# Low parts of a GRU's gate weights written by GpSimd and an accumulating DMA instead of VectorE

## The diff under test

The low parts of the six gate weights are no longer subtracted by VectorE from the staged copy. GpSimd writes minus the high part where the low part is wanted, and then issues a DMA that reads the weights from memory once more and adds them onto it. GpSimd does this for the six slices in order, ahead of its DMA that sums the gate biases. The first gate product waits for the six DMAs (`wd`), and chi, which lies over the first staging places, waits for the high parts (`wh`) alone. The staged copy is still loaded, for ScalarE's cast.

```diff
@@ -841,8 +840,6 @@
                 for k in range(3, NT // 2 + 1):
                     low_msg(0, k)
-                for n in first_gate_weights:
-                    weights_low(n)
                 nodes_late(last_sums)
@@ -1259,6 +1258,14 @@
+        def weights_low(n):
+
+            src, _place, hi, lo = WTS[n]
+            pool.wait_ge(wh, n + 1)
+            nc.gpsimd.tensor_scalar(lo, hi.bitcast(F32), -1.0, None, ALU.mult).then_inc(wn, 1)
+            pool.wait_ge(wn, n - NM + 1)
+            pool.dma_start(lo, src.bitcast(F32R), accum_op=ALU.add).then_inc(wd, 16)
+
@@ -1267,6 +1274,8 @@
         def late():
+            for n in range(NM, NW):
+                weights_low(n)
             pool.wait_ge(gb, 32)
             pool.dma_start(gate_b[:, 0:2 * D], t["b_hh"][:, 0:2 * D], accum_op=ALU.add).then_inc(bs, 16)
@@ -1336,7 +1345,7 @@
             if first(b):
-                act.wait_ge(wo, NM + DC)
+                act.wait_ge(wh, NM + DC)
@@ -1554,8 +1563,6 @@
                 if first(b) and n == 7:
                     v.wait_ge(bs, 16)
-                if first(b) and n in GATE_AT:
-                    weights_low(GATE_AT[n])
@@ -1665,7 +1672,7 @@
             if first(g_b) and g_k == 0:
-                pe.wait_ge(wo, NW)
+                pe.wait_ge(wd, 16 * (NW - NM))
```

More of the change, by code:

```diff
@@ L552, in _ @@
             def _(v):
-                (nodes_early, square_s, operands, low_msg, mask, weights_low, first_gate_weights,
-                 nodes_late) = nodes_vector(v)
+                (nodes_early, square_s, operands, low_msg, mask, nodes_late) = nodes_vector(v)
                 links = [0]
@@ L1079, in nodes_stage @@
     wo = m.sem("n_weights_lo")
+    wn = m.sem("n_gate_weights_minus_hi")
+    wd = m.sem("n_gate_weights_lo_by_dma")
     bs = m.sem("n_biases_summed_by_dma")
@@ L1592, in late @@
             norm(B - 1, NT - 1)
-        return early, square_s, operands, low_msg, mask, weights_low, FIRST_GATE, late
+        return early, square_s, operands, low_msg, mask, late
     def tensor(pe):
```

## What the kernel has to compute

```python
x_in = jnp.concatenate([x_conv, x_nmp], axis=-1)
gi = x_in @ w_ih.T + b_ih           # w_ih is (768, 512)
gh = x @ w_hh.T + b_hh              # w_hh is (768, 256)
r = jax.nn.sigmoid(gi_r + gh_r)
z = jax.nn.sigmoid(gi_z + gh_z)
nn_ = jnp.tanh(gi_n + r * gh_n)
return (1.0 - z) * nn_ + z * x      # followed by residual and layer norm
```

## Where the time went without the edit

| | before |
|---|---|
| median of 3 runs | 383.23 us (381.79 to 384.33) |
| the profiled execution's own time | 384.66 us |
| its span (slowest core; all cores 376.2 to 382.8) | 382.8 us |
| TensorE busy | 345.7 us, 90% |
| VectorE busy | 295.8 us, 77% |
| ScalarE busy | 145.7 us, 38% |
| GpSimd busy | 35.4 us, 9% |
| TensorE busy in 195 to 205 and 205 to 215 us | 8.21 and 9.40 us |
| VectorE busy in the same | 9.53 and 9.28 us |
| GpSimd busy in the same | 0.04 and 0.86 us |
| share of the DMA engines busy in the same | 0.71 and 0.63 |
| granted TensorE clock in the same | 1.00 and 1.00 |

### Profiler output for the unedited kernel

The page is one execution under the profiler, slowest core; times in us unless marked ns, Lnnn a source line. Parts: engine busy times, 40 slices in busy tenths (PEclk is TensorE's granted clock), DMA queues, the critical chain, the costliest instruction groups (busy, mean ns, idle before and its releaser), DMA issues.

```text
span 382.8 us, 4510 instructions; the slowest of 8 cores (376.2 to 382.8 us)
## 1 busy us (share of the span) xinstructions
PE 345.7 (90%) x1565; PEld 260.2 (68%) x1565; DVE 295.8 (77%) x535; ACT 145.7 (38%) x245; POOL 35.4 (9%) x57
## 2 busy tenths in 40 slices
PE   2999956978999999779997999998999999999992
PEld 0365755756888877448864686786787777778882
DVE  1418658898987798899999775897767777886885
ACT  1276835263337223420465534216223432331211
POOL 0123000000113002000000000000000000000343
PEclk9999968896999899969999999999899999999998
DMA  7999970000078606404556412102212221010110
GB/s 203 268 306 297 321 171 2 0 0 0 29 115 145 126 1 94 70 2 142 187 164 174 131 40 72 41 15 83 69 44 81 84 82 57 15 41 27 44 42 27
DMA packets 23247, 36.49 MB, mean 95 GB/s; under 512 B 2328, under 2 KB 15064, under 8 KB 23224
## 3 DMA queue, kind: packets, MB, share of 16 engines
q1 hardware_dynamic: 19080, 30.62, 26.8%
q0 software_dynamic: 3856, 5.51, 9.0%
q10 hardware_dynamic: 288, 0.08, 0.1%
HBM read 26.76 MB, written 4.19 MB: 81 GB/s over the span
## 4 chain that ended last, share of the span: by engine, by line
PE 59%; DVE 25%; issue 8%; ACT 4%; DMA 2%; POOL 0%; POOLq 0%; DVEq 0%; SPq 0%; ACTq 0%
PE f_pY L83 38%; PE f_pT L83 6%; DVE Dlo L632 4%; PE f_pH L83 3%; PE f_pY L907 3%; DVE Alo L1472 3%; PE f_pY L927 2%; PE f_pH L1635 2%; ACT E L1321 2%; DMA w<-in_l_w 2%; PE f_pY L917 1%; PE f_pT L1614 1%; PE f_pY L936 1%; DVE y L733 1%; DVE rz L1494 1%
## 5 line engine op out<-in xcount | busy, mean ns | idle before, releaser
L83 PE MATMUL f_pY<-Dhi,whi 128*128 128x512 f32 x140 | 59.9, 428 | 8.4 <-DVE wlo L657 4.0
L83 PE MATMUL f_pY<-Dlo,whi 128*128 128x512 f32 x140 | 59.0, 421 | 0.0
L83 PE MATMUL f_pY<-Dhi,wlo 128*128 128x512 f32 x140 | 58.4, 417 | 0.0
L83 PEld LDWEIGHTS f_pY<-Dhi,whi 128*128 128x128 f32 x140 | 28.7, 205 | 18.5 <-issue 5.8
L1466 DVE TENSOR_TENSOR E<-E,adj 128x512 f32<-128x512 f32 x32 | 22.2, 694 | 22.4 <-ACT E L1321 22.3
L466 ACT CAST Dhi<-Dt 128x1036 fp32r<-128x1036 f32 x18 | 18.2, 1056 | 48.9 <-DVE Dt L689 20.5
L83 PEld LDWEIGHTS f_pY<-Dhi,wlo 128*128 128x128 f32 x140 | 28.8, 205 | 7.0
L83 PEld LDWEIGHTS f_pY<-Dlo,whi 128*128 128x128 f32 x140 | 28.8, 205 | 6.5
L1357 ACT ACTIVATE th<-rz 128x512 f32<-128x512 f32 x16 | 10.1, 632 | 56.5 <-DVE rz L1494 56.5
L83 PE MATMUL f_pY<-Ahi,msgh 128*128 128x512 f32 x64 | 26.6, 416 | 4.4 <-DVE Alo L1472 4.4
L632 DVE TENSOR_TENSOR Dlo<-Dt,Dhi 128x1036 fp32r<-128x1036 f32 x18 | 21.4, 1233 | 6.7 <-ACT Dhi L466 6.7
(11 more groups left out here) (235 smaller groups left out, 808.2 us busy)
## 6 DMA issues: line engine op xcount, KB each, us to landing
adj<-in_adjT SPq DMA_DIRECT2D x32, 256.0 KB, 2.9
w<-in_l_w SPq DMA_DIRECT2D x10, 512.0 KB, 11.9
even<-in_conv_w SPq DMA_DIRECT2D x2, 1152.0 KB, 19.8
x<-in_x SPq DMA_DIRECT2D x4, 512.0 KB, 18.8
odd<-in_conv_w SPq DMA_DIRECT2D x2, 1024.0 KB, 20.9
y<-xlo POOLq DMA_DIRECT2D x4, 512.0 KB, 6.6
n_x<-x_scratch SPq DMA_DIRECT2D x16, 128.0 KB, 2.3
out<-outt SPq DMA_DIRECT2D x16, 128.0 KB, 1.9
```

Of the source, the lines that this page charges most:

```text
L83: last = nc.tensor.matmul(out, a, b, start=start and k == 0, stop=stop and k == len(steps) - 1)
```

## Timing with the edit

Slower: a run takes 2.4% more time than it did.

The kernel with the change took 394.73 us (median of 4 runs, 394.25 to 395.88), the kernel before 383.15 us. The ratio is 1.0241, 95% interval 1.0196 to 1.0286: slower by 2.4%, 9.2 us by the ratio. The medians, each of the slowest core, lie further apart, 11.6 us or 3.0%; the ratio is close to that of the mean spans of the cores in the profiled executions, 388.8 against 379.4 us (1.025). Ratios leave out executions in which one die ran clearly longer at a lower clock. The profiled execution of the changed kernel took 394.71 us, with spans of 383.5 to 392.9 us over the cores.

What follows compares the result with a forecast made beforehand. The prediction took TensorE and VectorE to alternate as the limit at 192 to 218 us, with TensorE the chain from the gates to the end. Its sum was 383.2 - 2.0 + 4.0 = 385.2 us, range 382.2 to 388.6.

Steps and rivals of the forecast that it cites:

- TensorE and VectorE alternate as the limit: At 192 to 218 us, VectorE nearly full and TensorE waiting for Alo; from 213.84 us TensorE is full.
- TensorE's 2.4 us of idle time: TensorE idle at 195 to 215 us, the most it could gain from 5.8 us taken off VectorE.
- the delay of the first gate: Gates begin about 2 us later than before; TensorE is the chain to the end, so this reaches the end.
- VectorE's relief: Six subtractions off VectorE before the gate: 2.0 us gained, last high part ready near 207.4 instead of 209.4 us.
- The tail: From last high part to last low part: 207.4 + 1.5 + 0.3 + 5.6 = 214.8, with shared queues 215.8 us.
- The handover: Semaphores between GpSimd's negation and the DMA behind the last high part: 0.3 us.
- The negation of 768 columns: On GpSimd behind the last high part: 1.2 to 1.7 us, from 0.57 us for 256 columns.
- The landing: Last weight DMA before the gate: about 5.6 us from the issue's start, somewhat later where queues are shared.
- The prediction's own way to a clear loss: GpSimd and accumulating DMAs slow down beside VectorE and the loads: 388 us or more; slower by over 1% had 0.23.
- Late adjacency tiles: Before the gate, adjacency loads share the queues with the weight DMAs, which land somewhat later than 214.8, say 215.8 us.
- The DMA that sums the gate biases: Last in GpSimd's order, lands at about 215 to 216.5 us and holds VectorE, but under the same wait.

## Afterwards

### Why the prediction was wrong

The main cause of the loss: the first gate product waits for the last low part of the weights, and the way to it, which was one subtraction of VectorE, became a queue of three slow steps. From the end of the last high part to the first gate matmul the kernel before took 4.5 us, mostly other work of TensorE; the changed kernel took 10.9 us (means of 8 cores), and in 4.7 us of these TensorE stood with only the last DMA to wait for, 1.9 to 6.3 us on each core. With only the sixth slice taken this way, and hardly any added traffic, the kernel was slower by 1.55% of the 2.41%; with the first four taken this way and the last two on VectorE it was slower by 0.29%; and with the six DMAs left out but all negations kept it was as fast as before (1.0005).

Point by point:

- That TensorE and VectorE alternate as the limit there, that at most TensorE's 2.4 us of idle time could be won, and that the delay of the first gate would reach the end: borne out. No run won more than 1.7 us, and the delays of this one stretch add up to 8.8 us of the 9.2 us lost.
- That VectorE's relief would bring the gate's needs forward by 2.0 us: wrong. This is the first step that failed. It brought nothing: from the first cast of a gate weight to the end of the last one took 18.5 us instead of 17.8. On seven cores it took 17.6 to 18.2 us, as before, and on the eighth 22.0. A product of two SBUF operands that began together with a negation of GpSimd took mostly 1.8 instead of 0.7 us, two or three times on most cores. On the eighth core one took 2.11 us, TensorE stood for 1.44 us, and it was granted 0.50 for the next 20 us. With ScalarE negating instead, these products took 0.7 us and the casts were through 1.7 us sooner than before. With GpSimd negating but no DMA issued in between, its negations fell at other moments, none of these products took over 1.2 us, and the casts were through 1.5 us sooner. So the gain was there to be had, and it was lost where negations and products met. The Trainium skill, in "SBUF — State Buffer", section "Who interferes with whom", says that a VectorE instruction with two SBUF inputs contends with a GpSimd instruction that reads SBUF. The trace agrees for most products that began together with a negation, and the sums onto y, whose other operand is in PSUM, took 1.15 us beside the same negations, as before. It also shows overlaps that cost nothing: a product with two SBUF inputs that began in the middle of a negation took 0.72 us.
- The tail was priced at 8.4 us behind the last high part (1.5 negation, 0.3 handover, 5.6 landing, 1.0 for shared queues) and measured 10.9. The handover was right, 0.30 us. The negation of 768 columns took 2.4 us, not 1.2 to 1.7: it was scaled from 0.57 us for 256 columns of another GpSimd instruction of the last stage, and 2.25 us is what it took with no other one near. The slice waited another 1.2 us for GpSimd to be done with the slice before it, on seven of eight cores; the prediction had no term for that, though negation, handover and issue take 3.4 us a slice and the last two casts came 2.3 us apart. The landing took 7.0 us on the mean, and 6.0 (5.5 to 6.8) where it was the only slice, so the 6.6 us forecast for shared queues were 0.4 too few. The prediction's own way to a clear loss, GpSimd and the DMAs slowed beside VectorE and the loads, is a part of this: about 0.2 us of the negation and 1.0 us of the landing.
- The clock had no term at all. Before, TensorE stood for 1.1 us at most in this stretch and was granted 1.00 ahead of the gate. Now it stands 1.9 to 6.3 us right before the gate, on core 3 after another 2.5 us, and is granted 0.50 there, the 1.2 GHz level. The first gate product takes 5.9 instead of 4.3 us on the mean: 1.6 us. On one core, which stood for 1.9 us, it took 4.3 us as before.
- Late adjacency tiles were named only as something that makes the weights land later. They were late themselves, and held VectorE for 3.5, 1.3 and 1.2 us on three cores, but in the changed kernel that lay mostly under the wait for the weights. Where ScalarE negated, and the weights came sooner, they held VectorE for up to 6.8 us on a core, and on four of eight cores they and not the weights delayed the gate. They cap what repairing the tail alone can give.
- The DMA that sums the gate biases, last in GpSimd's order, held VectorE for 2 to 7 us, and mostly under the same wait, as forecast, though it landed at 222.9 us on core 3 and not at 215 to 216.5. It shows once the DMAs are gone: then it takes back 1.3 us of the 1.6 us won.

The forecast sum was 383.2 - 2.0 + 4.0 us. By the runs it is 383.2 + 0.8 (casts) + 6.4 (tail, 10.9 - 4.5) + 1.6 (clock and the end of the first product) = 392.0 us, where the ratio gives 392.4. So the forecast was 6.8 us short of this sum, in three steps (rounded): 2.8 us of relief that didn't come, 2.5 us of tail and 1.6 us of clock. The rest to the median of 394.7 is in the spread of the slowest core, and what makes it stays open. It is open too how the 0.3% that was left with the last two slices on VectorE divides between traffic, blocked products and waits.

### What to carry to other kernels

Work taken off a busy engine is worth its time only if what replaces it is ready as soon; ask of each moved piece how long after its input its output is there, and whether a consumer stands right behind it. Here a subtraction of 0.98 us became 1.2 + 2.4 + 0.3 + 7.0 us. That was nearly harmless for the first four slices, the last of which had its high part 12.8 us ahead of the gate before the change (0.3% in time), and it was exposed for the last slice, which had 4.5 us. Give the slow way to the early pieces and keep the last ones on the fast engine. Where TensorE will stand, price the wait and also a lower clock behind it, here 1.6 us.

### What the runs showed of the hardware

- One fp32 tensor_scalar of GpSimd, 128 x 768 onto fp32r, took 2.25 us (2.23 to 2.27) where it was the only slice, and 2.1 to 3.1 us in the changed kernel; VectorE's subtraction of the same size, with two operands, took 0.98 us. The Trainium skill, in "GPSIMD Engine Reference", section "Engine selection", calls one-input elementwise work on GpSimd roughly line-rate; for this instruction the measurement is 2.3 times VectorE's time, and it decides.
- An accumulating DMA of 384 KB from memory onto SBUF landed 5.5 to 6.8 us after its issue began when it was the only one of its size, and after 6.6 to 7.9 us as the last of six. The one behind the single slice (256 KB) took 7.2 to 7.9 us, against 4.0 to 5.3 us with none ahead.
- With the DMA share at 1.0, loads of 256 KB on another queue landed after up to 10.3 us (at most 5.1 us before), though the typical one still took 2.8 to 3.2 us.
- A VectorE product with two SBUF operands, 0.69 us, took mostly 1.8 us (1.3 to 2.1) when it began together with a negation of GpSimd, and 0.72 us when it began in the middle of one.
- Before the change TensorE's granted clock stayed at 1.00 through the idle times ahead of the gate, 1.1 us at most. In the changed kernel it stood at 0.50 after 2.52 us on core 3, where seven of the first eight matmuls of the gate took 0.63 us each until it was back. On core 1 it fell to 0.50 after 1.44 us and was 1.00 after 1.94 us, so the length of the last idle time alone doesn't tell.
